# Attention of a transformer block: from single heads with split fp32r operands to pairs of heads in row and column tiles of TensorE

**Profile.** The page is one execution under the profiler, slowest core; times in us unless marked ns, Lnnn a source line. Parts: engine busy times, 40 slices in busy tenths (PEclk is TensorE's granted clock), DMA queues, the critical chain, the costliest instruction groups (busy, mean ns, idle before and its releaser), DMA issues. The chain is left out here.

```text
span 2389.7 us, 57263 instructions
## 1 busy us (share of the span) xinstructions
PE 2146.3 (90%) x13985; PEld 1915.3 (80%) x13985; DVE 1998.3 (84%) x5819; ACT 1683.8 (70%) x4324; POOL 264.6 (11%) x252
## 2 busy tenths in 40 slices
PE   5988599999999999987987796999999999999779
PEld 4878488888888888876877674989889889888657
DVE  6875689889989899887775785999999999999877
ACT  4553477778777777765562774888888888888667
POOL 0020211111111111110030320000000000000033
PEclk9999599999999999998998895999999999999889
DMA  2011577777777777740010324777777777777333
GB/s 59 1 39 35 116 171 173 170 171 170 171 171 170 172 174 173 171 107 23 1 53 1 107 69 101 175 173 174 176 175 174 175 174 173 174 174 174 74 89 88
DMA packets 223357, 305.30 MB, mean 128 GB/s; under 512 B 30240, under 2 KB 134208, under 8 KB 223296
## 3 DMA queue, kind: packets, MB, share of 16 engines
q1 hardware_dynamic: 223296, 304.57, 56.2%
HBM read 33.85 MB, written 2.10 MB: 15 GB/s over the span
## 5 line engine op out<-in xcount | busy, mean ns | idle before, releaser
L597 ACT ACTIVATE a_prob<-a_prob,a_neg_max 128x512 f32<-128x512 f32 (+3 forms) x1024 | 574.8, 562 | 244.5 <-DVE a_neg_max L664 244.4
L672 DVE TENSOR_TENSOR a_pt_lo<-bank,a_pt_hi 128x512 fp32r<-128x512 f32 (+1 forms) x768 | 435.9, 595 | 62.8 <-ACT a_pt_hi L603 55.9
L495 PE MATMUL bank<-a_k_head,a_q_head 128*128 128x512 f32 (+3 forms) x1024 | 342.2, 347 | 67.3 <-DMA a_k_head<-a_split 67.0
L603 ACT CAST a_pt_hi<-bank 128x512 fp32r<-128x512 f32 (+1 forms) x768 | 364.9, 507 | 4.4 <-PE bank L514 4.4
L514 PE MATMUL bank<-ident,a_prob 128*128 128x128 f32 x2560 | 365.8, 274 | 0.5 <-DVE a_pt_lo L672 0.2
L531 PE MATMUL bank<-a_pt_hi,a_v 128*128 128x512 f32 (+3 forms) x1024 | 316.6, 322 | 0.0
L496 PE MATMUL bank<-a_k_head,a_q_head 128*128 128x512 f32 (+3 forms) x1024 | 306.0, 324 | 0.0
L532 PE MATMUL bank<-a_pt_lo,a_v 128*128 128x512 f32 (+3 forms) x1024 | 303.7, 323 | 0.0
L514 PEld LDWEIGHTS bank<-ident,a_prob 128*128 128x128 f32 x2560 | 296.2, 142 | 2.3 <-DVE a_pt_lo L672 2.1
L691 DVE SCALAR_TENSOR_TENSOR x_tokens<-bank,a_inv,x_tokens 128x128 f32 (+1 forms) x1024 | 287.4, 343 | 2.8 <-PE bank L544 2.6
L544 PE MATMUL bank<-a_wo,a_av_t 128*128 (+1 forms) x2048 | 276.7, 278 | 9.1 <-DVE x_tokens L691 5.0
(11 more groups left out here) (236 smaller groups left out, 3896.7 us busy)
## 6 DMA issues: line engine op xcount, KB each, us to landing
a_k_head<-a_split SPq DMA_DIRECT2D x512, 256.0 KB, 3.9
a_q_head<-a_split SPq DMA_DIRECT2D x512, 128.0 KB, 2.9
a_xt_seq<-a_xt_full SPq DMA_DIRECT2D x128, 256.0 KB, 4.0
a_qk_pair<-a_qk_split SPq DMA_DIRECT2D x252, 128.0 KB, 2.8
t_w<-in_L_ffn_w SPq DMA_DIRECT2D x64, 256.0 KB, 3.7
early<-in_L_ffn_w SPq DMA_DIRECT2D x32, 256.0 KB, 3.0
x_tokens<-in_L_attn_x SPq DMA_DIRECT2D x4, 512.0 KB, 6.2
a_wo<-in_L_attn_w_out SPq DMA_DIRECT2D x4, 512.0 KB
```

Of the source, the lines that this page charges most:

```text
L495: pe.matmul(at, q_head[:, u, rows], k_head[:, u, 0, keys], start=True, stop=False)
L597: nc.scalar.activation(tile, tile, ACT.Exp, bias=neg_max[:, u, i:i + 1], scale=-1.0, accum_out=total[:, u, i:i + 1]).then_inc(s_exp, 1)
L603: nc.scalar.copy(pt_hi[:, u, at:at + size], to[:, 0:size]).then_inc(s_th, 1)
L672: nc.vector.tensor_tensor(pt_lo[:, u, at:at + size], to[:, 0:size], pt_hi[:, u, at:at + size].bitcast(F32), ALU.subtract).then_inc(s_tl, 1)
```

**Timings so far.**

| | us |
|---|---|
| median of 3 runs | 2394.22 (2391.41 to 2395.33) |
| span of the profiled execution, first to last instruction | 2389.7 |
| PE busy (matmul) | 2146.3 (90%) |
| DVE busy | 1998.3 (84%) |
| ACT busy | 1683.8 (70%) |
| POOL busy | 264.6 (11%) |

**Reference program.**

```python
def _L0_attn_ref(x, w_qkv, w_out, b_out):
    qkv = x @ w_qkv
    q, k, v = jnp.split(qkv, 3, axis=-1)          # 16 heads of 64
    q = q * 64 ** -0.5
    sim = jnp.einsum('bhid,bhjd->bhij', q, k)
    sim = sim + rel[None, :, :] * slopes           # rel = -|i - j|
    sim = jnp.where(causal, mask_value, sim)
    attn = jax.nn.softmax(sim, axis=-1)
    out = jnp.einsum('bhij,bhjd->bhid', attn, v)
    return out @ w_out + b_out

def _L1_attn_ref(x, w_kv_down, w_kv_up, w_q, w_out):
    k, v = split((x @ w_kv_down) @ w_kv_up)
    att = softmax(causal(einsum('bqhd,bkhd->bhqk', x @ w_q, k) * 64 ** -0.5))
    return einsum('bhqk,bkhd->bqhd', att, v) @ w_out

x = x + 0.5 * _L0_ffn_ref(_layernorm(x)); x = x + _L0_attn_ref(_layernorm(x)); x = x + 0.5 * _L0_ffn_ref(_layernorm(x))
x = x + 0.5 * _L1_ffn_ref(_layernorm(x)); x = x + _L1_attn_ref(_layernorm(x)); x = x + 0.5 * _L1_ffn_ref(_layernorm(x))
```

**Modification.** A slot now handles a pair of heads. Queries and keys stay as projected, one head on partitions 0 to 63 and the other on 64 to 127, and are split into high and low halves in place; the scores of a head are three fp32r products over 64 rows, alternating between the two heads. The slope of the distance bias is folded into the queries (divided by it) and into the shift instruction. GpSimd multiplies the probabilities by the inverse of the row's sum before they are transposed. The transposed probabilities are copied to SBUF as fp32, not split; the value sums are fp32 products with 64 columns of weights, one head to PSUM partitions 0 to 63 and the other to 64 to 127. One fp32 output product and one add serve the pair. Values are projected for half of the heads of a sequence and 128 tokens at a time, by three fp32r products. The operand copies by DMA are gone, other than those of the tokens. Removed lines stand in the kernel above.

```diff
+N_PAIRS = B * PAIRS
...
+SHIFTS = ((0, 3), (1, 3), (0, 2), (0, 0), (1, 2), (1, 0), (0, 1), (1, 1))
+TURNS = (((0, 0),), ((0, 1), (0, 3)), ((1, 0),), ((1, 1), (1, 3)), ((0, 2), (1, 2)))
+PT_AT = {(0, 0): 0, (0, 1): 512, (0, 3): 896, (1, 0): 1024, (1, 1): 1536, (1, 3): 1920, (0, 2): 2048, (1, 2): 2304}
...
+            parts = ((0, wq, slice(0, 1024)), (1, wk, slice(0, 1024)), (2, wv[:], slice(0, 1024)))
...
+    xs, ys, zs = bank[0:2], bank[2:4], bank[4:6]
+    turn0, turn1 = bank[6:8]
+    slopes = [float(s) for s in alibi_slopes()]
+    turn_to = (turn0, turn1, turn0, zs[1], turn1)
+    def score_at(u, i):
+        return {3: xs[u][:, 0:512], 2: ys[u][:, 0:384], 0: ys[u][:, 384:512], 1: zs[u][:, 0:256]}[i]
...
+        xt_seq = sb("xt_seq", [P, 2, T], F32R)
+        q_pair = sb("q_pair", [P, 2, 2, T], F32R)
+        k_pair = sb("k_pair", [P, 2, 2, T], F32R)
+        v = sb("v", [P, 2, TT, T])
+        prob = sb("prob", [P, 2, 2, CAUSAL])
+        neg_max = sb("neg_max", [P, 2, 8])
+        total = sb("total", [P, 2, 8])
+        inv = sb("inv", [P, 2, 8])
+        pt = sb("pt", [P, 2, 2 * CAUSAL])
         av_t = sb("av_t", [P, T])
...
+            slot(0, 2, "STVPA")
+            with loop(0, B - 1) as b:
+                for k in range(3, PAIRS + 3):
+                    slot(b, k, "STVPAO")
+            for k in range(3, PAIRS + 3):
...
+                def scale(n, ring):
+                    pool.wait_ge(s_inv, n + 1)
+                    pool.sem_inc(s_seen, 1)
+                    for o, (u, i) in enumerate(SHIFTS):
+                        tile = prob[:, ring, u, PROB_AT[i]:PROB_AT[i] + P * (i + 1)]
+                        nc.gpsimd.tensor_scalar(tile, tile, inv[:, ring, o:o + 1], None, ALU.mult).then_inc(s_n, 1)
+                with pool.Fori(0, N_PAIRS // 2) as i:
+                    scale(2 * i, 0)
+                    scale(2 * i + 1, 1)
...
+                def project(b, k, i):
+                    n, p = PAIRS * b + k, k % PAIRS
+                    to, done = (xs[0], s_q) if i == 0 else (xs[1], s_k)
+                    if past(n):
+                        pe.wait_ge(s_sh, 8 * (n - 1) + 1 + i)
+                    hi, lo = (w_split[:, i, h, P * p:P * p + P] for h in range(2))
+                    xh, xl = xt_hi[:, seq(b, k)], xt_lo[:, seq(b, k)]
+                    pe.matmul(to[:], hi, xh, start=True, stop=False)
+                    pe.matmul(to[:], hi, xl, start=False, stop=False)
+                    pe.matmul(to[:], lo, xh, start=False, stop=True).then_inc(done, 1)
+                def values(b, k):
+                    n = PAIRS * b + k
+                    half, j = (k + 2) // 4 % 2, (k + 2) % 4
+                    if past(n + 1):
+                        pe.wait_ge(s_sh, 8 * n + 4)
+                    else:
+                        if past(n + 2):
+                            pe.wait_ge(s_vc, n + 2)
+                    pe.wait_ge(s_xt[j], 32 * (seq(b, k + 2) + 1))
+                    cols, tile = slice(T * half, T * half + T), slice(P * j, P * j + P)
+                    pe.matmul(ys[0][:], xt_seq[:, 0, tile], w_split[:, 2, 0, cols], start=True, stop=False)
+                    pe.matmul(ys[0][:], xt_seq[:, 1, tile], w_split[:, 2, 0, cols], start=False, stop=False)
+                    pe.matmul(ys[0][:], xt_seq[:, 0, tile], w_split[:, 2, 1, cols], start=False,
+                              stop=True).then_inc(s_v, 1)
+                def scores(b, k):
+                    n, ring = PAIRS * b + k, k % 2
+                    pe.wait_ge(s_ql, n + 1)
+                    pe.wait_ge(s_kl, n + 1)
+                    for i in (0, 3, 2, 1):
+                        for u in range(2):
+                            if i == 0 and u == 0:
+                                pe.wait_ge(s_vc, min(n + 2, N_PAIRS) if isinstance(n, int) else n + 2)
+                            if i == 0 and u == 1 and past(n - 3):
+                                pe.wait_ge(s_x, n - 3)
+                            if i == 1 and u == 0 and past(n - 2):
+                                pe.wait_ge(s_ac, n - 2)
+                            if i == 1 and u == 1 and past(n - 1):
+                                pe.wait_ge(s_ta, 2 * n - 2)
+                            rows = slice(DH * u, DH * u + DH)
+                            pe.matmul(score_at(u, i), q_pair[rows, ring, 0, P * i:P * i + P],
+                                      k_pair[rows, ring, 0, 0:P * (i + 1)], start=True, stop=False)
+                        for u in range(2):
+                            rows = slice(DH * u, DH * u + DH)
+                            pe.matmul(score_at(u, i), q_pair[rows, ring, 1, P * i:P * i + P],
+                                      k_pair[rows, ring, 0, 0:P * (i + 1)], start=False, stop=False)
+                        for u in range(2):
+                            rows = slice(DH * u, DH * u + DH)
+                            ins = pe.matmul(score_at(u, i), q_pair[rows, ring, 0, P * i:P * i + P],
+                                            k_pair[rows, ring, 1, 0:P * (i + 1)], start=False, stop=True)
+                            if i != 0:
+                                ins.then_inc(s_s, 1)
+                def turn(b, k, c):
+                    n, ring = PAIRS * b + k, k % 2
+                    if c == 0:
+                        pe.wait_ge(s_n, 8 * n + 8)
+                    if c == 0 and past(n):
+                        pe.wait_ge(s_td, 3 * n - 1)
+                    if c == 1 and past(n):
+                        pe.wait_ge(s_td, 3 * n)
+                    if c == 2:
+                        pe.wait_ge(s_td, 3 * n + 1)
+                    if c == 3:
+                        if not isinstance(n, int) or n + 1 < N_PAIRS:
+                            pe.wait_ge(s_sh, 8 * (n + 1) + 8)
+                        else:
+                            pe.wait_ge(s_ta, 2 * n)
+                    if c == 4:
+                        pe.wait_ge(s_ta, 2 * n + 1)
+                    for u, j in TURNS[c]:
+                        for i in range(j, TT):
+                            col = PT_AT[u, j] - 512 * c + P * (i - j)
+                            src = PROB_AT[i] + P * j
+                            ins = pe.transpose(turn_to[c][:, col:col + P], prob[:, ring, u, src:src + P], ident[:])
+                    ins.then_inc(s_t, 1)
+                def sum_values(b, k):
+                    n, p, ring = PAIRS * b + k, k % PAIRS, k % 2
+                    pe.wait_ge(s_td, 3 * n + 3)
+                    pe.wait_ge(s_ta, 2 * n + 2)
+                    pe.wait_ge(s_vc, 8 * b + k // 4 * 4 + 4)
+                    if not isinstance(n, int) or n + 2 < N_PAIRS:
+                        pe.wait_ge(s_sh, 8 * (n + 2) + 7)
+                    else:
+                        pe.wait_ge(s_ac, n)
                     for j in range(TT):
+                        for u in range(2):
+                            at = PT_AT[u, j]
+                            col = P * (p % 4) + DH * u
+                            ins = pe.matmul(zs[0][DH * u:DH * u + DH, P * j:T], v[:, p // 4, j, col:col + DH],
+                                            pt[:, ring, at:at + T - P * j], start=j == 0, stop=j == TT - 1)
+                    ins.then_inc(s_a, 1)
+                def output(b, k):
+                    n, p = PAIRS * b + k, k % PAIRS
+                    pe.wait_ge(s_ac, n + 1)
+                    if not isinstance(n, int) or n + 3 < N_PAIRS:
+                        pe.wait_ge(s_sh, 8 * (n + 3) + 6)
+                    else:
+                        pe.wait_ge(s_x, n)
                     for i in range(TT):
+                        ins = pe.matmul(ys[1][:, P * i:P * i + P], av_t[:, P * i:P * i + P], wo[:, p],
                                         start=True, stop=True)
+                    ins.then_inc(s_o, 1)
+                def slot(b, k, work):
                     if "S" in work:
+                        scores(b, k)
+                    if "T" in work:
+                        turn(b, k - 1, 0)
+                        turn(b, k - 1, 1)
+                    if "P" in work:
+                        project(b, k + 1, 0)
+                    if "T" in work:
+                        turn(b, k - 1, 2)
+                    if "P" in work:
+                        project(b, k + 1, 1)
+                    if "T" in work:
+                        turn(b, k - 1, 3)
+                    if "V" in work:
+                        values(b, k)
+                    if "T" in work:
+                        turn(b, k - 1, 4)
                     if "O" in work:
+                        output(b, k - 3)
                     if "A" in work:
+                        sum_values(b, k - 2)
                 slots(slot, pe.Fori)
             @block.scalar
             def _(act):
+                def exponential(b, k, o):
+                    n, ring = PAIRS * b + k, k % 2
+                    u, i = SHIFTS[o]
```

(244 more changed lines are left out.)

323 lines of the change are left out of this document (80 added, 243 removed).

**Outcome.** Change in run time: +16.2%.

The changed kernel takes 2,782.2 us (median; 2,778.8 to 2,784.2) against 2,392.8 us before: the ratio is 1.162 (95% interval 1.161 to 1.164), 389 us slower.

A forecast was written before the change was run, and what follows sets the result against it. TensorE was taken to bound both attention stages; its summed work falls from 12.75 to 10.65 us a pair, 270 us over 128 pairs, giving 2,125 us (range 2,040 to 2,270), with GpSimd's loop just inside.

The forecast's parts named there:

- about 3.1 us by the plain copy of 512 columns at 614 ns: GpSimd's new normalisation of the probabilities, 2,560 columns a pair, was priced at about 3.1 us from a plain copy.
- the loop at 9 to 10 us a pair: Exponential, reciprocal, GpSimd scaling, two groups of transposes, their copies, next pair's exponentials: estimated just inside TensorE's time.
- TensorE's 10.65: TensorE's work a pair after the change: projections 1.6, values 0.8, scores 2.0, transposes 2.6, sums 2.6, output 1.05 us.
- the two heads' tiles overlap: In scores and value sums on TensorE, both heads' tiles run at the same time: scores 2.0 us, sums 2.6 us.
- The rival named in the prediction: The two heads' tiles do not overlap: 4.6 us more, 15.2 us a pair, about 2,700 us; chance of slower 0.11.
- The saving: TensorE's work in the attention stages falls by 2.1 us a pair, 270 us over 128 pairs.
- a summed price of 12.75 us before: TensorE's work a pair before the change, summed from instruction prices, held near one measured pair of 12.49 us.
- VectorE and ScalarE were rightly not named as bounds: VectorE loses probability remainders and three quarters of output adds, ScalarE one of two output copies; neither should bound.

**Why the prediction was wrong.**

The forecast was 2,125 us, a gain of 270 us; measured was a loss of 389 us. The main cause is the division by the row sums, which the change put on GpSimd between the exponentials and the transposes of the probabilities: written as a tensor times a scalar of the partition, it takes 8.5 us a pair, stands in a loop that sets the pair at 15.1 to 15.2 us, and leaves TensorE a 3.2 us gap after which the granted clock falls. With the same numbers multiplied on GpSimd as two tensors (5.5 us a pair) the kernel took 2,235.0 us instead of 2,782.2; with the division left out, 2,215.0 us.

- **The step that failed: "about 3.1 us by the plain copy of 512 columns at 614 ns".** The price of GpSimd's division was taken from a plain copy on the same engine. The real instruction took 1,565 ns for that size, and the eight of a pair 8.5 us. The closer warning was in the profile of before: the bias on the same engine, two operands, 1,041 ns; other GpSimd instructions there took up to 1,561 ns at this size, and the copy was the cheapest of all. The prediction set the loop at 9 to 10 us a pair, inside TensorE's 10.65; with 8.5 us for 3.1, even that estimate would have been over 14 us and the forecast slower. The rest of the loop, 6 to 7 us by that estimate, measured 6.4 us, but with the slow clock in it; with the clock kept full it was 4.7 us, so that agreement is luck.
- **The clock was left out.** All prices were read at the full clock, which a saturated TensorE had. The changed loop, with its gaps, did not keep it: behind a 3.2 us gap the granted clock was 0.54, near the lower level of 1.2 GHz, and eight transposes took 1.75 us instead of 1.04. Those transposes and the projections stand in the loop, so the gap lengthened itself. With the gap filled by thirteen useless products a pair the clock stayed at 1.00 (the level of 2.4 GHz) and the kernel took 2,532.6 us, 250 us less. The Trainium skill, on the page TensorE: Matmul & The Clock Gate, section "HAM oscillation — how this bites in real kernels", describes a loop whose every turn waits and then starts at the lower clock; this case's trace agrees, at 0.50, 0.54 and 0.50 behind three gaps that follow one another.
- **That the two heads' tiles overlap was right; that the sum of TensorE's work met the pair was luck.** Scores of a pair took 2.2 us (forecast 2.0) and sums 2.3 us (forecast 2.6). With the division left out, a pair took 10.8 us against the sum of 10.65, but TensorE was busy for only 9.9 us of it (the twenty transposes, priced at 2.6 us, take 2.0 at the full clock) and waited 0.9 us for a copy on VectorE, a wait that the sum does not have. The rival named in the prediction, tiles that do not overlap at about 2,700 us, came near the measured time for a reason that the trace refutes.
- **The saving was a little too large even so.** It was taken from a summed price of 12.75 us before, while a pair took 12.0 to 12.2 us over the stages. Without the division a pair takes about 1.35 us less than that, 173 us over 128 pairs, close to what that run gained on the kernel before (178 us).
- **VectorE and ScalarE were rightly not named as bounds** of the changed kernel: 120 and 122 us busy of 240. But VectorE's order of work still counts: it makes the 0.9 us wait just named, and with the division moved to it the kernel took 2,418.1 us.

**What to carry to other kernels.**

When a change puts a new step between the work of one turn and the next, add up the whole loop with the price of that very instruction form, and against it the time that the busiest engine needs for a turn. An engine that is half idle can set the time when its step stands in the loop; the sign is that every engine's busy share falls at once and the same wait returns in each turn. Price TensorE at the clock that it will have with its new gaps, and before moving a step to a faster engine look at what that engine has queued behind it.

**What the runs showed of the hardware that was not expected.**

On GpSimd one tensor times a scalar of each partition cost more than a product of two tensors: 606, 928, 1,246 and 1,565 ns for 128, 256, 384 and 512 columns of fp32, against 402, 616, 829 and 1,041 ns for the product. The lengths hardly vary (of the 1,024 scalings of the changed kernel the shortest took 601 ns and the longest 1,570; the mean at 512 columns was 1,566 ns with the gap of TensorE filled), so neighbours do not explain them. Why the one form is slower was not tried. The Trainium skill, on the page GPSIMD Engine Reference, section "4.1 Engine selection", calls operations with one input roughly line-rate and those with two about twice as slow as on VectorE. Taken as an operation with one input, this form differs, at 1,565 ns for 512 columns against 483 on VectorE, and the measurement decides.

VectorE did the same scaling of 512 columns in 483 ns on average, under a third of GpSimd's time.

Gaps of about 1.1 us in each pair left the granted clock of a stage at 1.00 (the division as a product of two tensors); gaps of 3.4 us on average brought its mean to 0.84. With the division on VectorE the clock fell to 0.50 behind two gaps of 1.57 and 1.55 us with about 1 us of work between them, and the mean of that stage was 0.98.
